# Early gathers without plain transfers on GpSimd, places made on VectorE, ten early groups instead of eight

## The diff under test

GpSimd's three loads and stores, its subtraction and its cast go. SyncE loads `dst_rows` (now 128 rows of 13 tiles) and the first node of every tile, VectorE bounds the first nodes of the tiles and makes the places, and SyncE stores them after chunk 16. GpSimd issues the gathers of the lifted groups one behind the other. There are ten of these instead of eight; the two whose rooms the setup still uses land in an extra buffer `raw`. Of the source indices, those of 32 further groups are loaded as before, the rest behind the stores of the table.

```diff
-LIFT = 8
+LIFT = 10
+SOON = 32
...
-        KVB = ROOM0
-        RP = NG // TILES
-        dst_r = z_live[0:RP].rearrange("p c n -> p (c n)")[:, 0:TILES * EG].bitcast(I32)
-        rel_r = rel_wide[0:RP].rearrange("p s e -> p (s e)")[:, 0:TILES * EG]
-        first_r = sb("first_r", [RP, TILES], I32)
+        KVB = 8
+        TP = NT // P
+        dst_r = z_live[:, :, :].rearrange("p c n -> p (c n)")[:, 0:NT].bitcast(I32)
+        rel_r = rel_wide[:, :, :].rearrange("p s e -> p (s e)")[:, 0:NT]
+        first_r, low_r, high_r, mid_r = (sb(f"{k}_r", [P, TP], I32) for k in ("first", "low", "high", "mid"))
+        turn_r, lag_r, end_r = (sb(f"{k}_r", [P, TP]) for k in ("turn", "lag", "end"))
+        steps_i = xq[:, BLK - WIN:BLK].bitcast(I32)
+        steps = xq[:, BLK - 2 * WIN:BLK - WIN]
+        tile_i = xq[:, 0:TP * TURNS].bitcast(I32)
+        raw = sb("raw", [P, KVB - ROOM0, EG])
...
+        def raw_of(g, j):
+
+            room = room_of(g)
+            return raw[:, g, j * D:(j + 1) * D] if room < KVB else kv[:, room, j, 0:D]
...
+                if k == 1:
+                    sp.dma_start(first_r[:, :], first_tiles).then_inc(rows_landed, 16)
+                if k == 4:
+                    sp.dma_start(dst_r, dst_rows).then_inc(rows_landed, 16)
...
-            sp.dma_start(src_t[:, LIFT * TILES:NT], src[:, LIFT * TILES:NT]).then_inc(idx_landed[1], 16)
+            soon = (LIFT + SOON) * TILES
+            sp.dma_start(src_t[:, LIFT * TILES:soon], src[:, LIFT * TILES:soon]).then_inc(idx_landed[1], 16)
...
+                if c == 16:
+                    sp.wait_ge(rel_made, 1)
+                    sp.dma_start(rel_rows.rearrange("g e -> (g e)").rearrange("(p c) -> p c", p=P), rel_r).then_inc(rel_stored, 16)
+            sp.dma_start(src_t[:, soon:NT], src[:, soon:NT]).then_inc(idx_landed[2], 16)
...
-            sp.wait_ge(rel_moved, 64)
+            sp.wait_ge(rel_stored, 16)
...
-                        out=kv[:, room_of(g), j, 0:D], out_offset=None, in_=x,
+                        out=raw_of(g, j), out_offset=None, in_=x,
...
-            for g in range(4):
+            for g in range(LIFT):
+                if room_of(g) == SLOTS - 2:
+                    pool.wait_ge(setup_step, 5)
                 lift(g, kv_landed[room_of(g)])
-            pool.wait_ge(x_landed[len(LOADS) - 1], 16)
-            nc.gpsimd.dma_start(dst_r, dst_rows.rearrange("(p q) e -> p (q e)", q=TILES)).then_inc(rel_moved, 16)
-            pool.wait_ge(setup_step, 5)
-            pool.wait_ge(rel_moved, 16)
-            nc.gpsimd.dma_start(first_row.rearrange("(a g) -> a g", a=1), first_t[0:1, :]).then_inc(rel_moved, 16)
-            lift(4, kv_landed[room_of(4)])
-            pool.wait_ge(rel_moved, 32)
-            nc.gpsimd.dma_start(first_r[:, :], first_row.rearrange("(p q) -> p q", q=TILES)).then_inc(rel_moved, 16)
-            lift(5, kv_landed[room_of(5)])
-            pool.wait_ge(rel_moved, 48)
-            wide = first_r[:, :].unsqueeze(2).to_broadcast([RP, TILES, EG])
-            by_group = dst_r.rearrange("p (q e) -> p q e", q=TILES)
-            nc.gpsimd.tensor_tensor(by_group, by_group, wide, ALU.subtract).then_inc(rel_made, 1)
             pool.wait_ge(rel_made, 1)
-            nc.gpsimd.tensor_copy(rel_r, dst_r).then_inc(rel_made, 1)
-            pool.wait_ge(rel_made, 2)
-            nc.gpsimd.dma_start(rel_rows.rearrange("(p q) e -> p (q e)", q=TILES), rel_r).then_inc(rel_moved, 16)
-            for g in range(6, LIFT):
-                lift(g, kv_landed[room_of(g)])
             nc.gpsimd.memset(z_live[0:ZROWS], 0.0).then_inc(z_moved, 1)
...
+                if n == LIFT + SOON:
+                    pool.wait_ge(idx_landed[2], 16)
...
+                if room_of(g) < KVB:
+                    act.wait_ge(kv_stored[room_of(g)], stores_into(room_of(g)))
...
+            tiles = tile_i.rearrange("p (i w) -> p i w", w=TURNS)
+            for k, (reached, count, lag) in enumerate(((kq, turn_r, 0), (q_rest, lag_r, (SLOTS - LAG) * TILES))):
+                flags = reached[:, :, :].rearrange("p j d -> p (j d)")[:, 0:TP * TURNS].rearrange("p (i w) -> p i w", w=TURNS)
+                nc.vector.tensor_scalar(flags, tiles, float(-lag), None, ALU.is_ge).then_inc(tile_step, 1)
+                dve.wait_ge(tile_step, 2 * k + 1)
+                nc.vector.tensor_reduce(count[:, :], flags, AX.X, ALU.add).then_inc(tile_step, 1)
+            dve.wait_ge(tile_step, 4)
+            nc.vector.tensor_scalar(low_r[:, :], lag_r[:, :], float(BLK), float(-BLK), ALU.mult, ALU.add).then_inc(tile_step, 1)
+            nc.vector.tensor_scalar(end_r[:, :], turn_r[:, :], float(BLK), float(REACH), ALU.mult, ALU.add).then_inc(tile_step, 1)
+            dve.wait_ge(tile_step, 6)
+            nc.vector.tensor_scalar(high_r[:, :], end_r[:, :], float(N - WIN), None, ALU.min).then_inc(tile_step, 1)
...
+                if c == 11:
+                    dve.wait_ge(rows_landed, 32)
+                    dve.wait_ge(tile_step, 7)
+                    nc.vector.tensor_tensor(mid_r[:, :], first_r[:, :], low_r[:, :], ALU.max).then_inc(tile_step, 1)
+                if c == 12:
+                    dve.wait_ge(tile_step, 8)
+                    nc.vector.tensor_tensor(first_r[:, :], mid_r[:, :], high_r[:, :], ALU.min).then_inc(tile_step, 1)
+                    dve.wait_ge(tile_step, 9)
+                    wide = first_r[:, :].unsqueeze(2).to_broadcast([P, TP, P])
+                    nc.vector.tensor_tensor(rel_r.rearrange("p (i e) -> p i e", e=P), dst_r.rearrange("p (i e) -> p i e", e=P), wide, ALU.subtract).then_inc(rel_made, 1)
...
-        "dst_rows": dst_p.reshape(groups, EG),
+        "dst_rows": dst_p.reshape(P, -1),
         "first": dst_p[0::EG],
+        "first_tiles": np.repeat(dst_p[0::EG], TILES).reshape(P, -1),
```

More of the change, by code:

```diff
@@ L23, with build @@
 LN_EPS = 1e-5
-def build(nc, x, xT, src, dst, dst_rows, first, edgeT, wq, wk, wv, we, gamma, beta, out):
+def build(nc, x, xT, src, dst, dst_rows, first, first_tiles, edgeT, wq, wk, wv, we, gamma, beta, out):
     from contextlib import ExitStack
@@ L73, in build @@
         rel_rows = nc.dram_tensor("rel_rows", (NG, EG), BF16).ap()
-        first_row = nc.dram_tensor("first_row", (NG,), I32).ap()
         z_far = nc.dram_tensor("z_far", (HEADS, N), F32).ap()
@@ L106, in build @@
         iota_i = sb("iota_i", [P, HALF], I32)
-        steps_i = sb("steps_i", [P, WIN], I32)
-        steps = sb("steps", [P, WIN])
         minus_w = sb("minus_w", [P, 1])
@@ L175, in build @@
         wqe_landed = sem("wqe_landed")
-        idx_landed = [sem(f"idx_landed{k}") for k in range(2)]
+        idx_landed = [sem(f"idx_landed{k}") for k in range(3)]
         ends_landed = sem("ends_landed")
@@ L207, in build @@
         onehot_done = sem("onehot_done")
-        rel_moved = sem("rel_moved")
+        rows_landed = sem("rows_landed")
+        tile_step = sem("tile_step")
         rel_made = sem("rel_made")
+        rel_stored = sem("rel_stored")
         rel_landed = [sem(f"rel_landed{s}") for s in range(RELS)]
@@ L475, in _ @@
             nc.gpsimd.iota(iota_i[:, :], pattern=[[1, HALF]], base=0, channel_multiplier=0).then_inc(consts_made, 1)
-            nc.gpsimd.iota(steps_i[:, :], pattern=[[-PARTS, WIN]], base=-PARTS, channel_multiplier=1).then_inc(consts_made, 1)
+            nc.gpsimd.iota(steps_i, pattern=[[-PARTS, WIN]], base=-PARTS, channel_multiplier=1).then_inc(consts_made, 1)
+            nc.gpsimd.iota(tile_i.rearrange("p (i w) -> p i w", w=TURNS), pattern=[[1, TP], [-SLOTS * TILES, TURNS]], base=-SLOTS * TILES, channel_multiplier=TP).then_inc(consts_made, 1)
             nc.gpsimd.iota(base_i, pattern=[[BLK, TURNS + 1], [0, SLOTS]], base=-BLK, channel_multiplier=0).then_inc(consts_made, 1)
@@ L775, in lift_turn @@
                 for j in range(TILES):
-                    last = pe.transpose(lift_t[g % 2][:, j * P:(j + 1) * P], kv[:, room_of(g), j, 0:D], ident[:, :])
+                    last = pe.transpose(lift_t[g % 2][:, j * P:(j + 1) * P], raw_of(g, j), ident[:, :])
                 last.then_inc(lift_turned, 1)
@@ L885, in _ @@
             nc.vector.memset(eps_ln[:, :], LN_EPS)
-            dve.wait_ge(consts_made, 4)
+            dve.wait_ge(consts_made, 5)
             nc.vector.tensor_scalar(centre[:, :], ident[:, :], -1.0 / D, None, ALU.add)
             nc.vector.tensor_tensor(sel0[:, :], ident[0:ZROWS + HEADS, 0:HEADS], ident[0:ZROWS + HEADS, ZROWS:ZROWS + HEADS], ALU.add)
-            nc.vector.tensor_scalar(steps[:, :], steps_i[:, :], 0.0, None, ALU.is_ge).then_inc(setup_step, 1)
+            nc.vector.tensor_scalar(steps, steps_i, 0.0, None, ALU.is_ge).then_inc(setup_step, 1)
             dve.wait_ge(setup_step, 1)
-            nc.vector.tensor_reduce(minus_w[:, :], steps[:, :], AX.X, ALU.add).then_inc(setup_step, 1)
+            nc.vector.tensor_reduce(minus_w[:, :], steps, AX.X, ALU.add).then_inc(setup_step, 1)
             dve.wait_ge(setup_step, 2)
@@ L1137, in _ @@
```

(2 more changed lines are left out.)

## The program it belongs to

```python
Q, K, V = ((x @ W).reshape(N, 8, 16) for W in (WQ, WK, WV))
Eh = (edge_attr @ WE).reshape(E, 8, 16)
score = exp(clip((K[src] * Q[dst] / sqrt(16) * Eh).sum(-1, keepdims=True), -5, 5))
wV = segment_sum(V[src] * score, dst, N)
Z = segment_sum(score, dst, N)
h = x + (wV / (Z + 1e-6)).reshape(N, 128)
h = (h - h.mean(0)) * rsqrt(h.var(0) + 1e-5) * bn_gamma + bn_beta
out = layernorm(x + h, axis=-1)
```

## Where the time went without the edit

| what | us |
|---|---|
| median of three runs | 2721.22 |
| the profiled execution's own time | 2718.83 |
| span of its profile | 2717.0 |
| TensorE busy in the span | 2160.7 |
| VectorE busy in the span | 1751.7 |
| GpSimd busy in the span | 1641.2 |
| start of the first edge product (L810) | 127.12 |

### Its profile

How to read it: one execution, slowest core, us unless ns; L and a number is a source line. 1 busy time by engine, 2 the same in 40 slices (tenths; PEclk the granted TensorE clock), 3 DMA queues, 4 the chain that set the end, 5 groups by cost and what they waited for, 6 DMA issues and landing times.

```text
span 2717.0 us, 41280 instructions
## 1 busy us (share of the span) xinstructions
PE 2160.7 (80%) x10810; PEld 1839.8 (68%) x10810; DVE 1751.7 (64%) x3718; ACT 803.8 (30%) x1868; POOL 1641.2 (60%) x1705
## 2 busy tenths in 40 slices
PE   8477887787788788877878878877788888877886
PEld 7366776676677677666667767766676767766775
DVE  5175766666666666666676666666666667666686
ACT  2232222222322322322232232232232222222235
POOL 6566666666666665666666666666665666666604
PEclk9766656656655655666665565666656556666567
DMA  9555555555555555555555555555555555555543
GB/s 367 151 167 173 162 162 162 161 165 167 159 166 168 160 169 155 173 159 161 166 165 159 169 161 163 164 164 166 166 163 165 161 165 165 160 166 158 157 158 100
DMA packets 250816, 452.97 MB, mean 167 GB/s; under 512 B 98046, under 2 KB 105550, under 8 KB 249912
## 3 DMA queue, kind: packets, MB, share of 16 engines
q1 hardware_dynamic: 171120, 234.55, 29.8%
q0 software_dynamic: 79536, 217.00, 26.7%
HBM read 421.39 MB, written 29.98 MB: 166 GB/s over the span
## 4 chain that ended last, share of the span: by engine, by line
DVE 34%; PE 31%; issue 16%; another core or an unknown queue 13%; DVEq 5%; ACT 1%; POOL 0%; DMA 0%; SPq 0%; POOLq 0%; ACTq 0%
PE agg_ps L818 8%; DVE kq L1107 7%; PE eh_ps L810 7%; DVE ssum L1110 7%; PE aux_ps L830 6%; DVE ring L961 5%; DVE kq L1101 4%; PE qe_ps L801 4%; DVEq L1040 3%; PE agg_ps L820 3%; DVE onehot L1036 2%; DVE z_live L1051 1%; DVE acc L1050 1%; DVE z_live L1060 1%
## 5 line engine op out<-in xcount | busy, mean ns | idle before, releaser
L537 POOL DMA_INDIRECT ring<-kv_rows,src_t x1629 | 1561.8, 959 | 951.2 <-issue 429.3
L810 PE MATMUL eh_ps<-we_sb,ea 128*128 128x128 f32 x3328 | 788.6, 405 | 271.1 <-issue 178.8
L810 PEld LDWEIGHTS eh_ps<-we_sb,ea 128*128 128x128 f32 x3328 | 691.6, 303 | 306.1 <-issue 292.3
L818 PE MATMUL agg_ps<-onehot,ring 128*128 128x42 f32 x3328 | 664.7, 363 | 179.7 <-issue 138.1
L818 PEld LDWEIGHTS agg_ps<-onehot,ring 128*128 128x128 f32 x3328 | 651.2, 287 | 218.8 <-issue 211.8
L1101 DVE TENSOR_TENSOR kq<-ring,qe_ps 128x512 f32<-128x512 f32 x416 | 282.1, 678 | 748.3 <-remote 448.1
L615 ACT ACTIVATE qe_ps<-sclip 128x32 f32<-128x32 f32 x416 | 83.6, 201 | 1770.3 <-issue 1070.5
L1107 DVE TENSOR_TENSOR kq<-kq,eh_ps 128x512 f32<-128x512 f32 x416 | 286.2, 688 | 51.9 <-DVE kq L1101 5.3
L820 PE MATMUL agg_ps<-onehot,score 128*32 128x168 f32 x832 | 278.3, 428 | 36.5 <-issue 36.5
L610 ACT ACTIVATE ohT<-ohT,ones 126x512 bf16<-126x512 bf16 x416 | 300.2, 722 | 13.5
L608 ACT ACTIVATE ohT<-rel_wide,minus_w 126x512 bf16<-126x512 bf16 x416 | 294.9, 709 | 0.0
(11 more groups left out here) (136 smaller groups left out, 1043.4 us busy)
## 6 DMA issues: line engine op xcount, KB each, us to landing
ea<-in_edgeT SPq DMA_DIRECT2D x416, 256.0 KB
rel_wide<-rel_rows SPq DMA_DIRECT2D x208, 256.0 KB
ring<-kv_rows,src_t POOLq DMA_INDIRECT x1629
q_win<-q_rows SPq DMA_DIRECT2D x416, 31.5 KB
kv_rows<-ring SPq DMA_DIRECT2D x24, 512.0 KB
q_rows<-q_st SPq DMA_DIRECT2D x27, 360.0 KB
ring<-in_xT SPq DMA_DIRECT2D x12, 512.0 KB, 5.4
xq<-in_xT SPq DMA_DIRECT2D x25, 240.0 KB
```

The lines of the kernel that those rows point to most:

```text
L537: pool.indirect_dma_start(out=kv[:, s, j, :], out_offset=None, in_=kv_rows, in_offset=bass.IndirectOffsetOnAxis(ap=src_t[:, n * TILES + j: ...
L810: last = pe.matmul(eh_ps[s % 2][:, j * P:(j + 1) * P], ea[:, s % EARS, j * P:(j + 1) * P], we_sb[:, :], start=True, stop=True)
L818: pe.matmul(msg_ps[s % 2], kv[:, room_of(s), j, D:KV], onehot[:, s % 8, j, :], start=(j == 0), stop=(j == TILES - 1))
```

## On the chip

About level: a run takes 0.39% more time than it did.

The changed kernel takes 2732.69 us (median of 8 runs, 2729.41 to 2734.29) against 2721.67 us (8 runs, 2719.93 to 2725.54) before it: the ratio is 1.0039, 95% interval 1.0028 to 1.0050, 11 us slower. The profiled span grew from 2717.0 to 2730.3 us, and 11.5 of these 13.3 us lie ahead of the edge stage: its first product starts at 138.66 instead of 127.12.

A forecast was written before the change was run, and what follows sets the result against it. The prediction took TensorE to pace setup and the gathers to set the end of the lifted groups' stall, all in the first 130 us. It summed -14 + 4 + 1 = -9 us to 2712 us, 8 times in 10 between 2700 and 2721.

The forecast's parts named there:

- the last table gather issued earlier: Before the edge stage: the last table gather before GpSimd waits for group 0 comes near 100 instead of 114.21, 14 us earlier.
- two more lifted groups: Lifted groups: two more, with products of 1.89 us each and transposes, cost about 4 us if they fall behind the stall.
- setup held up by denser gathers: Setup: more gathers where the DMA engines are already full may hold it up by 1 us.
- Setup is paced by TensorE: Setup: TensorE sets the pace at about 1.9 us a chunk; GpSimd waits beside it, 8.11 us for its own plain load.
- The stall at the lifted groups: Lifted groups: VectorE's copy waits 22.43 us although its product is long done; the stall ends when the gathers do.
- The table gathers start at 71 instead of 75: After setup: table gathers wait only for the last stores; 24 instead of 32, 1.26 us apart, the last issued near 100.
- instructions that arrive late while gathers and loads fill the DMA queues: Lifted groups: the reading given for the stall, with VectorE's copy released 6 us after the last gather was issued.
- The way to the other side: Stall tied to code and edge loads stays; denser x gathers delay stores and setup: +7 us, 2728 us; slower by over 0.2%: 0.09.

## Review

### Why the prediction was wrong

The prediction said 2712 us (2700 to 2721) and named a gain of 9 us; the change costs 11. **The cause is the unbroken run of gathers on GpSimd.** Before, GpSimd issued 16 gathers of x and then waited for the last load of x and for its own plain load. The change takes those waits out and 32 gathers follow each other, to 42.60 us. Through most of such a run VectorE, ScalarE and TensorE hardly issue, and setup ends 19.5 us later (86.97 instead of 67.51). With the wait for the last load of x put back alone, the changed kernel took 2718.98 us instead of 2732.69; with 24 gathers in one run, and none between its plain transfers, the old kernel took 2731.78 us instead of 2722.63.

| kernel | gathers in the first run | last issued, us | chunk 3 copied, us | setup ends, us | time, us |
|---|---|---|---|---|---|
| before | 16 | 22.35 | 27.04 | 67.51 | 2722.63 |
| changed, the wait put back | 16 | 22.63 | 28.88 | 73.10 | 2718.98 |
| before, two groups moved ahead | 24 | 32.46 | 37.45 | 77.86 | 2731.78 |
| changed | 32 | 42.60 | 47.47 | 86.97 | 2732.69 |
| changed, destination rows loaded last | 32 | 42.60 | 47.48 | 87.23 | 2734.17 |

The time of the changed kernel comes from another series of runs than the four others; in that series the kernel before took 2721.67 us.

The prediction added up -14 us (the last table gather issued earlier), +4 us (two more lifted groups) and +1 us (setup held up by denser gathers). In the profiled executions the last table gather came 3.3 us later: setup gave +19.5 us, the shorter way from there to the first table gather -5.9 us and the eight gathers fewer -10.3 us. What follows the last gather gave +8.2 us and the edge and last stages +1.8 us, together +13.3 us.

Point by point:

- *Setup is paced by TensorE, GpSimd waits beside it and its waits are idle time to be saved.* This is the step that failed. The first half is true from 28 us on. But the old trace had the sign in it: VectorE waited 13.0 us for its copy of chunk 2, until 24.70, just after GpSimd's run ended with the gather issued at 22.35. The prediction read that kind of wait at the lifted groups only, and priced the denser gathers in setup at 1 us; setup ended 19.5 us later.
- *The stall at the lifted groups ends when the gathers do.* Right. The wait of VectorE ended at 120.28 before and 122.69 after, about 6 and 5 us after the last gather was issued (114.21, 117.51). With the table gathers of the old kernel held back until the lifted groups were done (2724.63 us), these groups ran without a stall, and it came later, from 99 to 142 us, beside the gathers issued from 91.23 to 135.34. The stall ends some 5 to 7 us behind the issue of the last gather, though, and in this last kernel GpSimd too stood still there for 6.23 us, on a product long done.
- *The table gathers start at 71 instead of 75 and the last is issued at 100.* The count, 24 instead of 32, was right and is worth 10.3 us. Their start was not: it hangs on the stores of setup and came at 88.74. Even with the one wait put back it was 75.11 (setup then ended at 73.10, 5.6 us later than before), no earlier than before, with the last at 103.87.
- *Two more lifted groups cost 4 us.* Too small. From the last gather to the first edge product the old kernel takes 12.9 us and the changed one 21.2. Before, the lifted groups' first transposes (70.17) came 5 us ahead of the first table gather (75.13); in the changed kernel both start together (88.78 and 88.74). So the stall catches more of the lifted work: VectorE has eight copies left behind it, over 15.2 us, instead of four over 6.1 us. In the changed kernel with the wait put back it is 20.6 us (103.87 to 124.44). So what was left of the predicted 9 us, with setup repaired, was 2.7 us at the start of the edge stage (124.44 against 127.12) and 3.7 us in the medians, 2722.63 less 2718.98, at a ratio of 0.998 to 1.000.
- *Reason given: instructions that arrive late while gathers and loads fill the DMA queues.* The gathers are shown to be the cause, full queues are not. In the changed kernel the DMA share from 37 to 47 us is 0.20, and the stall goes on; with the one wait put back, it is 1.02 from 34 to 64 us beside 21 gathers, and TensorE is busy throughout. Of code loads, the queues of the changed kernel's stretch from 24 to 50 us list none (queue: packets, MB, share):

```profile
q1 hardware_dynamic: 1337, 4.81, 46.9%
q0 software_dynamic: 615, 1.25, 15.0%
```

  Code loads have queues of their own in this profile (q8, q14), with 160 packets in the whole span, four of them from 86 to 97 us. That speaks against late code, but does not rule it out, since a missing record would look the same, and so would a load that was asked for and not yet served.
- *The way to the other side* was told nearly as it came (denser x gathers delay setup, 2728 us), but with the wrong reason, through the stores, and as unlikely.

What stays open is by what path a run of gathers holds up the other engines. The Trainium skill, "SBUF — State Buffer", section "Who interferes with whom", has GpSimd and VectorE share one pair of ports and says "PE and ACT never wait on anyone". Here ScalarE waited 7.26 us for its copy of chunk 3, whose product was long done, and TensorE's products came one by one. So the ports that this sentence is about, or a lock between VectorE and GpSimd, can't be the whole of it. No run here told the paths apart. Nor did one price the ten lifted groups alone or the pause at another length than 16 gathers in the changed kernel, and the last 1.8 us, behind the start of the edge stage, were not looked into.

### What to carry to other kernels

An engine's wait that looks idle can be the pause in which the others get on: before taking waits out of a queue of indirect gathers, look at what VectorE, ScalarE and TensorE do beside its present runs, and try a pause in a run that lasts longer than the 16 gathers of the old kernel while others have work on the critical path. A cut at 16 is the only one that was measured here, and after it one run of 24 cost little. Waits marked "remote" in a trace, on an instruction whose inputs are long done, are the sign; find which engine stops just before they end, here 2 to 7 us before. Work taken off an engine that isn't the bottleneck is priced by what that engine then does sooner, and an experiment that only moves the pause tells it in one run.

### What the runs showed of the hardware

- While GpSimd issues indirect gathers one behind the other (one per 1.25 us, 128 rows each), the other engines fall behind, and are released 2 to 7 us after the last is issued. In the first runs, of 16 to 32 gathers of x, ScalarE was late after some 9 of them (a copy whose product was done at 14.39 us came at 16.91 in the kernel before, and one done at 13.83 came at 17.31 in the changed kernel) and VectorE after 10 or 11; in the runs of 24 and 32 gathers from the table it began after 7 or 8. The one exception is told last.
- In the middle of such a run TensorE does not stand quite still. In the old kernel with its table gathers held back, single products of 0.20 to 0.44 us started 0.7 to 1.4 us apart (103.38, 104.11, 105.53), and from 117.84 to 135.13 us 2.1 to 2.8 us apart, beside one gather every 1.26 us. The inputs of the first three were ready by 98.96, so they were not waiting for one another's data.
- The granted clock falls with it: 0.50 from 30 to 50 us in the changed kernel, the level of 1.2 GHz, with 5.26 us of TensorE's work, against 0.95 in the kernel before, where it was busy throughout. The stall was there first: from 12 to 22 us of the kernel before the granted clock was 1.00, while VectorE did nothing. But a part of its price comes from the clock: behind a stall eight products of a lifted group took 3.78 us (123.39) and a little later 1.89 us (127.71).
- The run of 24 gathers from 34.00 to 66.98 us (changed kernel with the wait put back) left the chunks at their pace for some 30 us, at a DMA share of 1.02. VectorE was busy 18.53 of the 20 us from 30 to 50, and single gathers beside its long operations took 1.20 to 2.25 us instead of 0.94. Why this run hurt so little (5.14 us at its end) is open; breaks made by VectorE's own work would fit, but that was not tried.
